# An adaptive-norm transformer layer on 8 cores: twelve staging tiles, a quarter of the queries moved into the first attention iteration, heads transposed first, scales and LoRA operands moved

**Profiler page.** The page is one execution under the profiler, slowest core; times in us unless marked ns, Lnnn a source line. Parts: engine busy times, 40 slices in busy tenths (PEclk is TensorE's granted clock), DMA queues, the critical chain, the costliest instruction groups (busy, mean ns, idle before and its releaser), DMA issues.

```text
span 1353.6 us, 17457 instructions; the slowest of 8 cores (1338.8 to 1353.6 us)
## 1 busy us (share of the span) xinstructions
PE 1222.9 (90%) x6408; PEld 575.1 (42%) x6408; DVE 575.9 (43%) x995; ACT 389.6 (29%) x482; POOL 136.0 (10%) x169
## 2 busy tenths in 40 slices
PE   4948977999998999979999986999899989998997
PEld 1424433444444444434444443444344434443443
DVE  0456734447787777455555543113202310231021
ACT  2435852102211211335455431330141014102400
POOL 2200003100000000011121110101100110020001
PEclk9977987999999999989999998999999989999999
DMA  8877749327764565678887789602200320020001
GB/s 273 272 233 219 209 118 286 119 78 241 236 205 170 217 214 213 175 230 272 267 278 272 265 246 281 235 1 94 93 0 1 115 73 1 26 100 32 0 31 62
DMA packets 85523, 218.38 MB, mean 161 GB/s; under 512 B 24224, under 2 KB 32416, under 8 KB 85440
## 3 DMA queue, kind: packets, MB, share of 16 engines
q1 hardware_dynamic: 56400, 170.99, 39.5%
q0 software_dynamic: 12144, 42.09, 8.7%
q10 hardware_dynamic: 16896, 4.20, 1.4%
HBM read 179.49 MB, written 37.75 MB: 160 GB/s over the span
## 4 chain that ended last, share of the span: by engine, by line
PE 70%; DVE 13%; DMA 8%; issue 5%; ACT 2%; SPq 1%; DVEq 0%; POOL 0%; ACTq 0%; POOLq 0%
PE PS L1003 32%; PE PS L1252 17%; PE PS L1296 16%; DMA ST<-wfcT_in 2%; DVE BC L642 2%; DMA R<-wq_in 2%; PE PS L1118 2%; DVE MA L495 2%; DVE amt L593 1%; DVE mcol L713 1%; DVE R L757 1%; DVE bst L526 1%; PE PS L1245 1%; DVE bst L527 1%; PE PS L1282 1%
## 5 line engine op out<-in xcount | busy, mean ns | idle before, releaser
L1003 PE MATMUL PS<-KF,QS 128*128 128x512 bf16 x1024 | 240.9, 387 | 12.5 <-DMA QS<-q_sc 6.4
L1003 PE MATMUL PS<-VT,R 128*128 128x512 bf16 x1024 | 231.4, 382 | 4.6 <-DVE BC L508 3.7
L1252 PE MATMUL PS<-R,KF 128*128 128x512 bf16 x1024 | 228.3, 381 | 0.0
L1296 PE MATMUL PS<-VT,R 128*128 128x512 bf16 x1024 | 226.3, 379 | 0.0
L992 ACT ACTIVATE R<-PS,bfc,qsc 128x512 bf16<-128x512 f32 x128 | 99.4, 778 | 277.4 <-PE PS L1252 277.3
L1003 PEld LDWEIGHTS PS<-KF,QS 128*128 128x128 bf16 x1024 | 100.2, 100 | 128.9 <-issue 23.4
L1003 PEld LDWEIGHTS PS<-VT,R 128*128 128x128 bf16 x1024 | 100.2, 99 | 124.6 <-issue 9.1
L1296 PEld LDWEIGHTS PS<-VT,R 128*128 128x128 bf16 x1024 | 99.5, 98 | 118.7 <-issue 1.0
L1252 PEld LDWEIGHTS PS<-R,KF 128*128 128x128 bf16 x1024 | 98.0, 98 | 122.0 <-issue 9.7
L1003 PE MATMUL PS<-R 128*128 128x512 bf16 x384 | 91.2, 392 | 3.2 <-DVE R L557 3.2
L1003 PE MATMUL PS<-R,BC 128*128 128x512 bf16 x288 | 71.3, 403 | 22.2 <-DVE R L757 13.5
(11 more groups left out here) (131 smaller groups left out, 1052.6 us busy)
## 6 DMA issues: line engine op xcount, KB each, us to landing
ST<-wfcT_in SPq DMA_DIRECT2D x46, 512.0 KB, 7.3
ST<-wpjT_in SPq DMA_DIRECT2D x42, 512.0 KB, 6.8
ST<-wmod_in SPq DMA_DIRECT2D x28, 512.0 KB, 5.3
R<-wpjT_in SPq DMA_DIRECT2D x22, 512.0 KB, 5.3
R<-wmod_in SPq DMA_DIRECT2D x20, 512.0 KB, 7.9
ST<-x_in SPq DMA_DIRECT2D x18, 512.0 KB, 5.9
R<-wfcT_in SPq DMA_DIRECT2D x18, 512.0 KB, 6.9
XR<-x_in POOLq DMA_DIRECT2D x16, 512.0 KB, 5.7
```

The source lines that it names most:

```text
L1003: return e.matmul(out=out, lhsT=lhsT, rhs=rhs, start=(k == 0), stop=(k == n - 1))
L1252: i_ = e.matmul(out=bank(oc % 8), lhsT=KF[:, o:o + 128], rhs=h2(tb)[:, ic * 512:(ic + 1) * 512], start=False, stop=(ic == 7))
L1296: e.matmul(out=bank(BO + vc), lhsT=hid(hc)[:, tt * 128:(tt + 1) * 128], rhs=VT[:, o:o + 512], start=(hc == 0), stop=False)
```

**Timings so far.**

| what | value |
|---|---|
| time, median of 3 (lowest to highest) | 1355.88 us (1355.42 to 1359.73) |
| the profiled execution: its time, its span | 1355.11 us, 1353.6 us (slowest core) |
| spans of the 8 cores | 1338.8 to 1353.6 us |
| TensorE busy (PE) | 1222.9 us, 90% |
| VectorE, ScalarE, GpSimd busy | 575.9, 389.6, 136.0 us |
| GB/s in the first six slices of 33.8 us each | 273, 272, 233, 219, 209, 118 |
| VectorE busy in these slices, tenths | 0, 4, 5, 6, 7, 3 |
| first query matmul, first score matmul, first flip | at 111.38, 191.23, 221.69 us |
| 32 score matmuls in a later iteration | 7.07 us |
| first feed-forward matmul | at 834.73 us |

**Computes.**

```python
mod = (silu(c) @ wmod).reshape(4, 6, 1, -1)
sa, ca, ga, sb, cb, gb = (mod[:, j] for j in range(6))
ga, gb = (sign-preserving: magnitude at least 0.25)
h = layernorm(x) * (1 + ca) + sa
# attention, width 1024, S = 4096
k, q, v = h @ Wk.T, h @ Wq.T, h @ Wv.T
e = q @ (k @ Wa.T).T
out = softmax(e) @ (v @ Wb.T)
x = x + ga * out
h = layernorm(x) * (1 + cb) + sb
# feed-forward 1024 -> 4096 -> 1024, weights rounded to 8 bit by their largest
# absolute value, plus a rank-16 LoRA term on each matrix
f = lin(gelu(lin(h, W_fc, b_fc, A_fc, B_fc)), W_proj, b_proj, A_proj, B_proj)
x = x + gb * f
```

**Change tried.** Staging: the ring of the first loads has twelve tiles instead of eight. Four are the second half of VT's first part (free until token 8 is written), four lie in R2 where M was; M moves to R1. Queries: 24 of the 32 query blocks are computed ahead of attention, with token 12 on one token behind each query; the last 8 queries and tokens 28 to 31 are computed inside iteration 0, in two groups of four behind the score halves, in banks 4 and 5. The reload of the first query tiles waits for the first eight stores only. Heads: heads_t and the modulation of the heads (head_scale) stand at the beginning of an iteration on TensorE and VectorE, ahead of scores, amax and quant; the residual sum stays behind. The largest-magnitude reduction (scales) moves from the start of iteration 9 to the end of iteration 8, and the LoRA operands (lora_ops) from iteration 9 to the end of the last iteration, with their own loads.

```diff
+RING0 = (0, 1, 2, 3, 10, 11, 12, 13, 4, 5, 6, 7)
+RING1 = (4, 5, 6, 7, 0, 1, 2, 3)
 for _c in range(8):
-    _stage("wa", _c, "wa", _c + 1, len(LOADS) % 8)
-    _stage("wq", _c, "wq", _c + 1, len(LOADS) % 8)
+    _stage("wa", _c, "wa", _c + 1, RING0[len(LOADS) % 12])
+    _stage("wq", _c, "wq", _c + 1, RING0[len(LOADS) % 12])
...
 for _k in range(8, 32):
-    _x(_k)
+    _x(_k, RING1[len(LOADS) % 8])
...
-    if _i == I_FIN:
-        for _k in range(4):
-            _stage("lo", _k, "lora", _k + 1, RING[(len(LOADS) - N_START) % 6])
...
+    if _i == NQT - 1:
+        for _k in range(4):
+            _stage("lo", _k, "lora", _k + 1, (8, 9, 2, 3)[_k])
...
         if t < 8:
-            return R1[:, (t - 4) * 2048:(t - 3) * 2048].bitcast(F32)
-        return R3[:, (t - 8) * 2048:(t - 7) * 2048].bitcast(F32)
+            return R2[:, (t - 4) * 2048:(t - 3) * 2048].bitcast(F32)
+        if t < 10:
+            return R3[:, (t - 8) * 2048:(t - 7) * 2048].bitcast(F32)
+        return VT[:, 8192 + (t - 10) * 2048:8192 + (t - 9) * 2048].bitcast(F32)
...
-    m_sb, wvb = R2[:], R1[:]
+    m_sb, wvb = R1[:], R1[:]
...
+    def q_bank(n):
+        return n % 4 if n < 24 else 4 + n % 2
+    def tokens_after(n):
+        if n < 8:
+            return 8 + n // 2 if n % 2 == 1 else None
+        return n + 4 if n < 24 else None
...
-            for n in range(N_X + 4):
+            n_q = PLACE[("x", 20)]
+            for n in range(n_q):
                 load(n)
-            for s in range(8):
-                e.wait_ge(sm["qs%d" % s], 16 * 4)
+            e.wait_ge(sm["qb0"], 16 * 8)
...
-                if k in (10, 14, 18):
-                    own_block({10: 1, 14: 2, 18: 3}[k])
+                if k in (9, 14, 21):
+                    own_block({9: 1, 14: 2, 21: 3}[k])
...
                 if i >= 1:
                     sums(i - 1)
+                if i == 5:
+                    gate_evict(5, 2)
+                if i >= 2:
+                    head_scale(i - 2)
                 ... amax, quant1 ...
-                if i == I_FIN:
-                    scales()
+                if i >= 2:
+                    residual(i - 2)
...
                 if i == I_FIN:
                     scales2()
-                    lora_ops()
...
                 evict_a(i, 1)
+                if i == I_FIN - 1:
+                    scales()
+            lora_ops()
             sums(15)
-            head_rows(14)
+            head_scale(14)
+            residual(14)
...
                 if i == 0:
-                    e.wait_ge(sm["qmm"], 32)
+                    queries(24)
+                    query_store(24)
+                    queries(25)
+                    query_store(25)
+                    e.wait_ge(sm["xn"], 16)
                 e.activation(out=alphaA, in_=pE, func=AF.Exp, bias=mcol[:, m:m + 1],
...
+                if i == 0:
+                    for n in range(26, 29):
+                        queries(n)
+                        query_store(n)
                 e.wait_ge(sm["nm"], 3 * i + 3)
...
-            for n in range(32):
+            for n in range(24):
                 query_mm(n)
-                if n >= 16:
-                    tokens(n)
-                elif n % 2 == 1:
-                    tokens(8 + n // 2)
+                if tokens_after(n) is not None:
+                    tokens(tokens_after(n))
...
+                if i >= 2:
+                    heads_t(i - 2)
                 if i >= 1:
                     e.wait_ge(sm["expB"], i)
                 scores(i, 0, 0)
...
                 scores(i, 0, 1)
-                if i >= 2:
-                    if i >= 3 and i <= 5:
-                        e.wait_ge(sm["mev"], i + 1)
-                    heads_t(i - 2)
...
                 scores(i, 0, 3)
+                if i == 0:
+                    for n in range(24, 28):
+                        query_mm(n)
...
                 for part in range(4):
                     scores(i, 1, part)
+                if i == 0:
+                    for n in range(28, 32):
+                        query_mm(n)
```

More of the change, by code:

```diff
@@ L43, in _stage, with _wm, _x @@
     SLOT.append(slot)
[L46 to L51, removed]
+def _wm(k, slot):
+    _stage("wm", k, "mac", k + 1, slot)
+def _x(k, slot):
+    _stage("x", k, "xnp" if k % 2 else "xn", k // 2 + 1, slot)
 for _c in range(8):
-    _stage("wa", _c, "wa", _c + 1, len(LOADS) % 8)
-    _stage("wq", _c, "wq", _c + 1, len(LOADS) % 8)
+    _stage("wa", _c, "wa", _c + 1, RING0[len(LOADS) % 12])
+    _stage("wq", _c, "wq", _c + 1, RING0[len(LOADS) % 12])
 for _c in range(8):
-    _stage("wk", _c, "wk", _c + 1, len(LOADS) % 8)
+    _stage("wk", _c, "wk", _c + 1, RING0[len(LOADS) % 12])
 for _k in range(4):
-    _x(_k)
+    _x(_k, RING0[len(LOADS) % 12])
 for _k in range(16):
-    _wm(_k, 8)
+    _wm(_k, RING0[len(LOADS) % 12])
     if _k % 4 == 3:
-        _x(4 + _k // 4)
+        _x(4 + _k // 4, RING0[len(LOADS) % 12])
 for _k in range(8, 32):
-    _x(_k)
+    _x(_k, RING1[len(LOADS) % 8])
 N_X = len(LOADS)
 for _k in range(8):
-    _wm(16 + _k, 4)
+    _wm(16 + _k, len(LOADS) % 4)
 for _c in range(8):
@@ L107 @@
 SEMS = (
-    "ld0", "kset", "silu", "st0", "st1", "st2", "st3", "st4", "st5", "st6", "st7", "st8", "st9",
+    "ld0", "kset", "silu", "st0", "st1", "st2", "st3", "st4", "st5", "st6", "st7", "st8", "st9", "st10", "st11", "st12", "st13",
     "wa", "wq", "wk", "wv", "wb", "mac", "mpe", "mev", "gbst",
@@ L111 @@
     "bns", "lnv", "lstd", "rstd", "nmean", "xn", "xnp", "xtr", "kfe", "hown", "qmm", "qev",
-    "qs0", "qs1", "qs2", "qs3", "qs4", "qs5", "qs6", "qs7", "ql0", "ql1",
+    "qb0", "qb1", "qb2", "qb3", "ql0", "ql1",
     "sA", "sB", "mA", "nm", "expA", "expB", "corr", "resc", "linv",
@@ L234, in qring @@
         if t < 4:
-            return QS[:, t * 512:(t + 1) * 512]
-        return BC[:, 1024 + (t - 4) * 256:1024 + (t - 3) * 256].bitcast(BF16)
+            return BC[:, 1024 + t * 256:1024 + (t + 1) * 256].bitcast(BF16)
+        return XR[:, (t - 4) * 256:(t - 3) * 256].bitcast(BF16)
     def h2(tb):
@@ L322, in load @@
                     e.wait_ge(sm[FREED[BEFORE[n]][0]], FREED[BEFORE[n]][1])
-                if SLOT[n] >= 8 and BEFORE[n] is None:
+                if SLOT[n] in (8, 9) and BEFORE[n] is None:
                     e.wait_ge(sm["vmm"], 16)
@@ L335, in _ @@
                             ).then_inc(sm["ql%d" % i], 16)
-            for n in range(N_X + 4, N_START):
+            for n in range(n_q, N_START):
                 load(n)
@@ L341, in _ @@
                     e.wait_ge(sm["sB"], i)
+                    if (i + 1) % 4 == 0:
+                        e.wait_ge(sm["qb%d" % ((i + 1) // 4)], 16 * 8)
                     p = (i + 1) % 2
@@ L371, in _ @@
             e.wait_ge(sm["gbst"], 16)
+            e.wait_ge(sm["lora"], 4)
             e.dma_start(out=gbs_bc, in_=gb_hbm.to_broadcast([128, D])
@@ L422, in _ @@
                 cast("wb", c, wb_sb)
-            e.wait_ge(sm["xn"], 16)
-            e.wait_ge(sm["xnp"], 16)
             for c in range(8):
@@ L437, in _ @@
                 if t >= 0:
-                    if t >= 1:
+                    if t == 0:
+                        for b in range(4):
+                            e.wait_ge(sm["qb%d" % b], 16 * 8)
+                    else:
                         e.wait_ge(sm["x1s%d" % ((t - 1) // 4)], 16 * ((t - 1) % 4 + 1))
@@ L542, in ln_apply @@
                 else:
+                    if k == 8:
+                        e.wait_ge(sm["xnp"], 4)
                     if k == 16:
@@ L636, in lora_ops, with head_scale @@
                                         op0=OP.mult).then_inc(sm["lora"], 1)
-            def head_rows(t):
+            def head_scale(t):
                 e.wait_ge(sm["aht"], t + 1)
@@ L647, in head_rows, with residual @@
                 i_.then_inc(sm["ahe"], 1)
+            def residual(t):
                 e.wait_ge(sm["xr"], 16 * (t + 1))
@@ L686, in _ @@
                     qk += 1
-                if i == I_FIN:
-                    scales()
+                if i >= 2:
+                    residual(i - 2)
                 if i == 3 or i == 4:
                     col_evict(i)
-                if i == 5:
-                    gate_evict(5, 2)
-                if i >= 2:
-                    head_rows(i - 2)
                 e.wait_ge(sm["sA"], i + 1)
@@ L778, in _ @@
             ff_l1(0)
-            head_rows(15)
+            head_scale(15)
+            residual(15)
             e.wait_ge(sm["gbl"], 32)
@@ L854, in queries @@
                 e.wait_ge(sm["qmm"], n + 1)
-                if n >= 8:
-                    e.wait_ge(sm["qs%d" % (n % 8)], 16 * (n // 8))
-                e.activation(out=qring(n), in_=bank(n % 4), func=AF.Copy,
+                if n >= 8 and n % 8 == 0:
+                    e.wait_ge(sm["qb%d" % (n // 8 - 1)], 16 * 8)
+                e.activation(out=qring(n), in_=bank(q_bank(n)), func=AF.Copy,
```

(59 more changed lines are left out.)

**Predicted.** TensorE, busy for 90% of the span, was taken to bound the kernel. The terms 5 + 18 + 4 - 6 + 7 - 4 + 10 - 14 summed to 20 us saved, so 1336 us, range 1322 to 1349.

**Effect.** Run time went down by 1.7%.

The kernel takes 1333.95 us after the change (median of 4, 1332.76 to 1336.43) against 1356.18 us before in the same comparison: a ratio of 0.9832, 95% interval 0.9814 to 0.9851, or 22 us less. Ratios and ranges given here leave out executions in which a die ran at a lowered clock.

The account below looks back on a forecast made before the run.

Parts of the forecast that it names:

- staging ring: Ahead of the first query: twelve tiles keep more transfers in flight, but VectorE's sixteen accumulations still follow; 5 us gained.
- queries and reload: Last query to first iteration: filled gaps and hidden reload return 18 us, faster 32-matmul blocks 4; later tokens and weights cost 6.
- weights come later: First iteration: its accumulations get their modulation weights later; charged 6 us together with tokens arriving one per query.
- Scales and LoRA: Iteration with the scales: quantization tiles no longer queue behind LoRA tiles, 7 us back; LoRA work before last head scaling costs 4.
- Heads first: Iterations: removes 1.37 us in about four, most of 4.02 us and small waits, roughly 10; head-eviction wait in 13 costs 14.

**Why the prediction was right.**

The forecast was 1336 us against 1333.95 measured: 20 us less expected, 22 us less measured. The main cause is that TensorE stands still less up to the first transposition of iteration 0. That point came at 218.0 us before and 199.0 us after (median of the cores), 19 of the 22 us. On the slowest cores of the two profiled executions it came at 221.69 and 200.40 us, 21.3 us earlier. A shorter quantization stage (iterations 8 to 12) gives 5.8 us more at the median, and the tail takes 4.6 us back. Several terms were mis-sized and cancelled, so that the sum came out this close is in part luck: in the stages the staging ring gave 8.9 us for 5 forecast, queries and reload 10.8 for 16, and the iterations outside the quantization stage got 2.5 us shorter where the balance of the heads was to cost 4.

- **Staging ring, 5 us forecast.** Mis-sized at this point: the first query came 8.9 us earlier (109.2 to 100.3 us). The waits for token rows of 8.19 and 9.45 us fell to 2.53 and 5.90 us, and the transfers between 34 and 68 us rose from 269 to 318 GB/s. I had taken VectorE's sixteen accumulations of modulation weights for the next limit. They are: its waits for these weights ahead of the first query fell from 14.0 to 3.1 us in all, on the slowest cores, and what is left is mostly its own work. But this left room for more than 5 us. The longest of these waits before, and after, in VectorE's timeline:

```profile
74.83 1.28 DVE L495 SCALAR_TENSOR_TENSOR MA<-ST,scol,MA 128x1024 f32<-128x1024 f32 x1 [6.52 <-DMA ST<-wmod_in]
```

```profile
79.63 1.28 DVE L514 SCALAR_TENSOR_TENSOR MA<-VT,scol,MA 128x1024 f32<-128x1024 f32 x1 [1.79 <-DMA VT<-wmod_in]
```

With eight tiles alone restored the first query went back to 110.4 us and the first transposition of iteration 0 came 7.3 us later, but the time rose by only about 3 us, within the noise: some of the head start is lost to later waits, and what the whole time keeps of it stays open.
- **Queries and reload, 18 + 4 - 6 = 16 us forecast.** The mechanism held and the charge was too small: the stretch from first query to first transposition shrank by 10.8 us (108.8 to 98.0). The gaps closed about as forecast: ahead of the first scores from 6.38 to 0.95 us, ahead of the second half, for the exponential, from 6.14 to 0.36 us, and ahead of the first transposition from 5.46 to 2.70 us; the second half of the scores ran in 7.07 instead of 9.92 us. Both halves of this part are needed. With all 32 queries ahead again the stretch took 106.3 us, with the reload behind all stores 106.5 us. These two costs sum to more than 10.8 us, because waits for tokens among the queries, 2.3 us before and 8.7 us after (median of the cores), remain in both runs. On the slowest cores the three gaps shrank by 14.0 us and the two score blocks by 4.7, against 22 forecast, and the token waits grew by 5.3 (one of 2.34 us to 1.74 + 3.32 + 2.53). That makes 13.4 us where 10.4 were measured; a part of the difference is matmuls near half clock behind the new waits (eight in 3.26 us instead of 1.89 behind the 2.70 us, at a mean granted clock of 0.55). The forecast charged the token waits to the denser order of the tokens. That order explains the smaller part of their growth: with all queries ahead and the tokens in their old order 5.9 us were left. Nor is it the earlier first query: with eight staging tiles 8.3 us were left. What causes the rest no run separates.

The largest token wait is a chain and not a lack of transfer. VectorE's and ScalarE's timelines after, one line each:

```profile
124.52 2.68 DVE L578 TENSOR_SCALAR R<-KF,ca_col,sa_col 128x512 bf16<-128x512 bf16 x8 [4.87 <-ACT KF L865]
```

```profile
128.80 0.29 ACT L858 ACTIVATE std<-mv,epsc 128x1 f32<-128x1 f32 x1 [3.87 <-DVE mv L549]
```

VectorE stood 4.87 us in front of the third query operand block, waiting for a key tile that TensorE and ScalarE had yet to make, and so took the statistics of the next token late; ScalarE waited 3.87 us for those, and TensorE 3.32 us for ScalarE. The kernel before has the same chain at its fourth query operand block, where it cost TensorE the 2.34 us:

```profile
148.07 2.67 DVE L557 TENSOR_SCALAR R<-KF,ca_col,sa_col 128x512 bf16<-128x512 bf16 x8 [3.97 <-ACT KF L838]
```

Ahead of the last query, VectorE's accumulations waited for modulation weights, as its timeline shows:

```profile
190.36 1.28 DVE L514 SCALAR_TENSOR_TENSOR MA<-ST,scol,MA 128x1024 f32<-128x1024 f32 x1 [3.66 <-DMA ST<-wmod_in]
...
193.51 2.28 DVE L735 TENSOR_REDUCE mcol<-PS 128x1 f32<-128x2048 f32 x1
```

That delays the maximum of the second score half, which ScalarE needs before it evicts the query that frees the bank. This is the "weights come later" of the forecast.

- **Scales and LoRA, 7 us forecast and 4 charged.** Right in size: iterations 8 to 12 fell from 145.6 to 139.9 us, and with this part alone undone they took 147.9 us. The way to the feed-forward stage grew from 41.5 to 46.1 us, and with the part undone was 41.7. That the LoRA tiles and not the scales hold back the quantization is argued, since both were moved together. The tail's line after shows the last head scaling late behind the LoRA work:

```profile
776.94 5.30 PE L1053 MATMUL PS<-R,BC 128*128 128x512 bf16 x16 [2.52 <-DVE BC L663]
```

- **Heads first, 10 us forecast against 14 charged.** The forecast set waits that go, 1.37 us in about four iterations (three in the trace before) and most of 4.02 us, against one that comes in each of 13. The new wait was right (1.02 us in most iterations, 1.12 forecast), the balance was not. From iteration 2 to 8 it saved 1.3 to 3.5 us against the run with the heads back at their place; from 12 to 15 it cost 2.8 us. In iterations 8 to 12 it costs nothing on the median core (139.9 us, and 140.3 with the heads back), because stalls behind the quantization take what shorter iterations give; on a core without stalls, which takes 138.0 us with the change, four times an undisturbed iteration, the wait is paid in full. The stalls on the slowest core: VectorE waits for a weight tile and ScalarE for the store that frees an output tile.

```profile
617.02 0.75 DVE L621 TENSOR_SCALAR R<-R,inv 128x1024 f32<-128x1024 f32 x1 [6.35 <-DMA R<-wfcT_in]
```

```profile
620.37 1.06 ACT L964 ACTIVATE MA<-R 128x1024 bf16<-128x1024 f32 x1 [5.73 <-DMA wfq_sc<-MA]
```

The step that failed is the multiplication of one wait by all iterations, also by those in which another chain ends later. With the heads back alone the kernel took 1337.0 to 1346.2 us, no less than with the change. By the stages heads first comes out between a loss of 0.6 and a gain of 1.1 us; by the times it stays open, since the same unedited kernel spread from 1331.2 to 1343.0 us in a second comparison.

**What to carry to other kernels.**

Deepen a staging ring where early tiles are held by a slow reader, and read the gain at the next stages and not at the first: a part of it may turn into other waits (here 10.1 us at the first query, 7.3 us at the first transposition). Work moved into a gap must be fed: look for waits of its producers that were hidden before (here VectorE standing 4 us in front of an operand block whose input is not ready; no run moved the block) before booking the whole gap. An instruction placed right behind its producer's producer exposes a wait in each iteration, but it costs only in those iterations that nothing slower paces.

**What the runs showed that was not expected.**

With the ring deepened a core moved 318 GB/s between 34 and 68 us with its DMA engines busy for 99% of the stretch; before it was 269 GB/s at 82%. In one execution of the changed kernel the same four iterations (8 to 12) took 138.0 us on some cores and 146.0 us on another, though all run one program; on the slowest core the difference stands in the quantization's loads and stores. It goes far to decide which core is the slowest: in seven of the eight profiled executions of this text, all but that of the kernel before, the slowest core was within 0.2 us of the longest in these iterations.
